# A two-layer block on eight cores: chunk 1's local attention on PSUM banks of its own, and the instruction streams interleaved anew

**Trace summary.** The page is one execution under the profiler, slowest core; times in us unless marked ns, Lnnn a source line. Parts: engine busy times, 40 slices in busy tenths (PEclk is TensorE's granted clock), DMA queues, the critical chain, the costliest instruction groups (busy, mean ns, idle before and its releaser), DMA issues.

```text
span 325.2 us, 5641 instructions; the slowest of 8 cores (317.3 to 325.2 us)
## 1 busy us (share of the span) xinstructions
PE 273.4 (84%) x1745; PEld 222.6 (68%) x1745; DVE 201.6 (62%) x437; ACT 125.0 (38%) x266; POOL 53.7 (17%) x66
## 2 busy tenths in 40 slices
PE   5997679888999999799998536798986897989994
PEld 5843437566879868698697426655875676767894
DVE  1438599895862537755950889678847998413431
ACT  2001442444833757706663040023532333134743
POOL 4105232323111220204111000020000011002133
PEclk9999799999999999999999595955995599887999
DMA  6999930000000013000000000000000000000000
GB/s 129 316 323 288 244 151 2 2 3 1 2 3 0 0 19 46 2 0 2 1 3 0 0 0 0 2 1 0 0 2 1 0 0 4 0 0 2 16 1 19
DMA packets 7242, 12.89 MB, mean 40 GB/s; under 512 B 4023, under 2 KB 6173, under 8 KB 6445
## 3 DMA queue, kind: packets, MB, share of 16 engines
q1 hardware_dynamic: 7213, 12.53, 13.4%
HBM read 12.02 MB, written 0.51 MB: 39 GB/s over the span
## 4 chain that ended last, share of the span: by engine, by line
PE 56%; DVE 22%; issue 11%; ACT 6%; POOL 2%; DVEq 1%; DMA 1%; ACTq 0%; POOLq 0%
PE ps L1136 9%; PE ps L956 6%; PE ps L1074 5%; PE ps L940 5%; PE ps L941 5%; PE ps L1065 3%; DVE shared L548 3%; PE ps L1150 3%; PE ps L974 3%; PE ps L258 3%; DVE shared L473 3%; DVE shared L467 2%; PE ps L218 2%; ACT shared L1327 2%; PE ps L326 1%
## 5 line engine op out<-in xcount | busy, mean ns | idle before, releaser
L1679 DVE TENSOR_TENSOR p_hid<-p_sil,ps 128x256 f32<-128x256 f32 x68 | 27.6, 417 | 24.5 <-ACT p_sil L1327 24.0
L1327 ACT ACTIVATE p_sil<-ps 128x256 f32<-128x256 f32 x68 | 25.4, 383 | 34.0 <-PE ps L941 29.7
L1136 PE MATMUL ps<-shared,w_w 128*128 128x128 f32 x128 | 28.7, 396 | 0.6 <-ACT w_w L1327 0.6
L1136 PEld LDWEIGHTS ps<-shared,w_w 128*128 128x128 f32 x128 | 26.3, 220 | 3.5 <-issue 2.2
L258 PE MATMUL ps<-shared 128*128 128x512 f32 x48 | 26.0, 675 | 2.1 <-ACT shared L399 1.3
L1074 PE MATMUL ps<-w_ident,shared 128*128 128x128 f32 x128 | 17.7, 308 | 8.8 <-DVE shared L1862 8.8
L956 PEld LDWEIGHTS ps<-w_w,p_hid 128*128 128x128 f32 x144 | 20.8, 191 | 6.1 <-issue 4.7
L956 PE MATMUL ps<-w_w,p_hid 128*128 128x128 f32 x144 | 22.1, 278 | 2.3 <-DVE p_hid L1679 2.3
L1074 PEld LDWEIGHTS ps<-w_ident,shared 128*128 128x128 f32 x128 | 17.4, 223 | 9.2 <-issue 9.2
L1327 ACT ACTIVATE shared<-ps 128x256 f32<-128x256 f32 (+4 forms) x28 | 12.4, 478 | 28.7 <-PE ps L974 11.4
L1327 ACT ACTIVATE p_scaled<-ps,p_cw 128x128 f32<-128x128 f32 x68 | 20.9, 367 | 5.2 <-DVE p_cw L2123 3.0
(11 more groups left out here) (234 smaller groups left out, 506.3 us busy)
## 6 DMA issues: line engine op xcount, KB each, us to landing
w_w<-w SPq DMA_DIRECT2D x1, 2304.0 KB
w_w_up<-w_up SPq DMA_DIRECT2D x1, 2048.0 KB
shared<-w_qkv SPq DMA_DIRECT2D x1, 1536.0 KB, 9.5
late<-early_rows SPq DMA_DIRECT2D x1, 1183.0 KB, 12.1
w_w<-w SPq DMA_DIRECT2D x1, 1152.0 KB
w_w_dn<-w_dn SPq DMA_DIRECT2D x1, 1024.0 KB
shared<-w_out SPq DMA_DIRECT2D x1, 512.0 KB, 11.6
w_own_heads<-own_heads SPq DMA_DIRECT2D x1, 256.0 KB
```

Source lines behind the costliest of these rows:

```text
L1136: last = nc.tensor.matmul(state[:, h, :], blocks[:, n, first + h].rearrange("p b n -> p (b n)"), U_[:, n, :, first + h], start=True, stop= ...
L1327: return nc.scalar.activation(out_, in_, func, **kw)
L1679: tt(hid[:, u % RING, :], sil[:, u % RING, :], UP_BANK[u % RING][:, CH:2 * CH], ALU.mult).then_inc(mul, 1)
```

**Starting point.**

| | us |
|---|---|
| median of 2 runs | 328.68 |
| those two runs | 321.9 and 335.47 |
| the profiled execution | 326.73 |
| its span on the slowest core (4) | 325.2 |
| spans of the cores 0 to 7 | 319.6, 322.5, 325.1, 319.6, 325.2, 318.9, 319.3, 317.3 |
| granted TensorE clock, share of 2.4 GHz, on core 4 | 0.903 |
| PE, PEld, DVE, ACT, POOL busy | 273.4, 222.6, 201.6, 125.0, 53.7 |

**Task.**

```python
x = x + L0_attn(L0_cond(x))     # adapter, 16-head attention
x = x + L0_ffn(L0_cond2(x))     # modulated linear, then 8 experts and a shared one
x = x + L1_attn(L1_cond(x))     # the part that the change is about
x = x + L1_ffn(L1_cond2(x))     # generated linear map, norm, 8 experts
```

```python
# L1_cond: "local attention" of the 16 heads of one token among each other
kx = modulated_linear(x, s, k_aff_w, k_aff_b, k_w, k_b).reshape(B, N, 16, 8)
scores = einsum('bnhd,bnjd->bnhj', kx, kx) / sqrt(8)
out = einsum('bnhj,bnjd->bnhd', softmax(scores), kx).reshape(B, N, 128)
out = modulated_linear(out, s, o_aff_w, o_aff_b, o_w, o_b)
# L1_attn, for each token t, head and batch: two 8x8 states and one 8x8 system
h_kk = exp(f_t) * h_kk + outer(beta_t * k_t, k_t)
h_kv = exp(f_t) * h_kv + outer(beta_t * k_t, v_t)
o_t  = solve(h_kk + diag(lambda), q_t) @ h_kv
out  = rmsnorm(o * sigmoid(x @ gate_w1 @ gate_w2)) @ Wo
```

**Modification.**

1. Chunk 1's k stage gets banks 2 and 3: `M_BANK[1]` and `SCORE_BANKS[1]`. Chunk 0 stays on 4 and 5. Banks 2 and 3 are an up and a down bank of the expert units.
2. Four waits are taken out of the program: in `k_x2T(1)` the one on `kept7` of chunk 0, in `k_kx(1)` the one on `span1` of chunk 0, in `m_summed(0)` the one on chunk 1's `q`, and in `s_early` the one on chunk 1's `y1`.
3. The streams are interleaved anew on all engines. All units of mixture 1 now stand ahead of the end of `k_mix(0)`, and chunk 1's k stage up to its softmax and weighting is spread over the m stage of chunk 0. No instruction is added or dropped.

The core of the diff:

```diff
-    M_BANK = S_BANK = ps[:, 4, 0:CH], ps[:, 5, 0:CH]
+    S_BANK = ps[:, 4, 0:CH], ps[:, 5, 0:CH]
+    M_BANK = S_BANK, (ps[:, 2, 0:CH], ps[:, 3, 0:CH])
...
-    SCORE_BANKS = ps[:, 5, 0:OFF * H1], ps[:, 4, 0:OFF * H1]
+    SCORE_BANKS = [[ps[:, bank, 0:OFF * H1] for bank in banks] for banks in ((5, 4), (3, 2))]
...
             pe.wait_ge(acc, END[c] // 2)
-            if c:
-
-                pe.wait_ge(*m_act[c - 1].done(f"kept{PIECES[c - 1] - 1}"))
-            turned(M_BANK[0], acc0[c]).then_inc(k_pe[c]("x2T"), 1)
+            turned(M_BANK[c][0], acc0[c]).then_inc(k_pe[c]("x2T"), 1)
...
-            if c:
-
-                pe.wait_ge(*g_dve[c - 1].done("span1"))
-            else:
+            if c == 0:
                 pe.wait_ge(*su_act.done("uw1"))
...
-            if c == 0:
-                pe.wait_ge(*m_act[-1].done("q"))
-            else:
+            if c:
                 pe.wait_ge(*s_act[c - 1].done("res"))
...
-            pe.wait_ge(*k_dve[-1].done("y1"))
```

and of the lists, two lines of DVE's:

```diff
+            units.to(23)
+            generated_weights()
```

More of the change, by code:

```diff
@@ L1252, in then @@
             k_mix(0, 1, 1)
-            units.to(29)
+            k_x2T(1)
             k_y(0)
-            units.to(30)
+            k_kx(1)
             m_project(0)
-            units.to(32)
+            k_scores(1, 0)
+            k_scores(1, 1)
             m_gate_rank(0)
@@ L1272, in then @@
             m_states(0, 7)
-            k_x2T(1)
-            k_kx(1)
-            k_scores(1, 0)
-            k_scores(1, 1)
             k_mix(1, 0, 0)
@@ L1308, in then @@
             units.to(52)
+            s_znT(1)
             units.flush(2)
-            s_znT(1)
+            units.to(53)
             s_r1(1)
@@ L1521, in then @@
             k_x2T(0)
+            units.to(22)
             k_kxdup(0)
             f_e0(1)
-            units.to(21)
+            units.to(24)
             k_scores(0, 0)
-            units.to(22)
+            units.to(26)
             k_scores(0, 1)
-            units.to(24)
+            units.to(30)
             k_exp(0)
-            units.to(28)
+            units.to(36)
+            units.flush(1)
             k_y2T(0)
-            units.to(30)
+            k_x2T(1)
+            k_kxdup(1)
             m_tanh(0)
@@ L1535, in then @@
             m_planes(0)
-            units.to(32)
+            k_scores(1, 0)
+            k_scores(1, 1)
             m_gate(0)
-            units.to(34)
             m_blocks(0, 0)
-            units.to(36)
             m_blocks(0, 1)
@@ L1543, in then @@
             m_keep(0, 1)
+            k_exp(1)
             m_keep(0, 2)
-            units.flush(1)
             m_keep(0, 3)
@@ L1550, in then @@
             m_keep(0, 7)
-            k_x2T(1)
-            k_kxdup(1)
-            k_scores(1, 0)
-            k_scores(1, 1)
-            k_exp(1)
             k_y2T(1)
@@ L2198, in then @@
             m_key(0)
-            units.to(32)
             m_beta_key(0)
             m_span(0, 0)
-            units.to(33)
             m_added(0, 0)
-            units.to(34)
             m_span(0, 1)
-            units.to(35)
             m_added(0, 1)
-            units.to(36)
+            k_max(1)
+            k_sub(1)
+            k_sum(1)
+            k_probs(1)
+            k_weighted(1, 0, 0)
+            k_weighted(1, 0, 1)
             m_query(0)
-            generated_weights()
+            k_weighted(1, 1, 0)
+            k_weighted(1, 1, 1)
             m_diagonal(0)
-            k_xk(1)
-            next(first, None)
-            next(first, None)
-            k_kx0(1)
-            k_kx(1)
-            k_products(1, 0)
-            k_products(1, 1)
             next(first, None)
@@ L2247, in then @@
             next(first, None)
+            next(first, None)
             k_y1(1)
+            next(first, None)
+            next(first, None)
             next(first, None)
@@ L2253, in then @@
             next(first, None)
+            m_sigmoid(1)
             next(first, None)
-            next(first, None)
-            m_sigmoid(1)
             m_norms(1)
@@ L2259, in then @@
             m_norm_eps(1)
+            next(first, None)
             m_norm_guess(1)
+            m_norm_step(1, "w0")
             next(first, None)
[L2262 removed]
             m_norm_step(1, "a0")
+            next(first, None)
             m_norm_step(1, "c0")
@@ L2271, in then @@
             m_key(1)
+            next(first, None)
             m_beta_key(1)
+            next(first, None)
             m_span(1, 0)
-            m_rhs(0)
-            m_added(1, 0)
+            next(first, None)
+            next(first, None)
+            next(first, None)
+            m_added(1, 0)
+            m_span(1, 1)
+            m_rhs(0)
+            next(back_first, None)
+            m_added(1, 1)
+            next(back_first, None)
+            next(back_first, None)
+            m_query(1)
             next(back_first, None)
@@ L2331, in then @@
             next(second, None)
+            s_weights(0, "ranks")
+            next(second, None)
+            next(second, None)
             units.to(37)
             next(second, None)
+            s_weights(0, "kept")
             next(second, None)
@@ L2336, in then @@
             next(second, None)
-            s_weights(0, "ranks")
-            next(second, None)
-            s_weights(0, "kept")
-            next(second, None)
             s_weights(0, "sum")
+            s_weights(0, "over")
             next(second, None)
@@ L2344, in then @@
             next(second, None)
+            next(second, None)
+            s_weights(0, "weights")
+            next(second, None)
             units.to(40)
-            next(second, None)
-            next(second, None)
-            s_weights(0, "over")
             next(second, None)
@@ L2375, in then @@
             m_outputs(1, 0)
+            m_outputs(1, 1)
             units.to(47)
-            m_outputs(1, 1)
+            m_gate(1)
             units.to(48)
-            m_gate(1)
             s_norm(1)
```

111 lines of the change are left out of this document (42 added, 69 removed).

**Estimate beforehand.** PE was taken to bound stage A and DVE stage B; 9.3 - 14.4 - 3.4 = -8.5 us took the span from 325.2 to about 316.7, the profiled execution to 318.2. With 313.4 from the lower run, the middle was 315.5, range 309.5 to 322.

**Outcome.**

| | before | after |
|---|---|---|
| median of all runs | 326.75 us (10 runs) | **313.07 us** (11 runs) |
| the profiled execution | 326.73 us | 312.89 us |
| its span, slowest core | 325.2 us (core 4) | 311.3 us (core 2) |

The account below looks back on a forecast made before the run.

Parts of the forecast that it names:

- stage A: From 105.4 us to `m_diagonal(0)` at 178.4: bound by PE, to grow by 9.3 us, range +6.5 to +13.
- stage B: From `m_diagonal(0)` to `m_gate(0)`, 57.0 us: bound by DVE, to shrink by 14.4 us, range 12 to 16.
- The chain: From the end of `k_mix(0)` to chunk 0's first states, over DVE, ACT and POOL: 17.0 us before, taken at 16.5.
- the added work: Chunk 1's `k_scores`, `k_x2T(1)` and `k_kx(1)` moving into stage A on PE: taken at 4.9 us together.
- I take 8 idle: DVE's idle time left in stage B: 10.5 us before, less 2.4 and 1.7, plus 1.8, which is 8.2.
- some small gaps between dependent steps open again: In stage B on DVE: gaps that chunk 1's work had filled were to reopen; no size of their own given.
- To `m_diagonal(1)`: From `m_gate(0)` to `m_diagonal(1)`, 8.03 us: the 3.09 us wait and `m_query(1)` go, -3.4 us, or -2.
- Behind it: From `m_diagonal(1)` to the end, 81.8 us: taken as unchanged, between -1 and +1 us.
- larger gain: Rival: the chain to the states shrinks to 15 us and stage B's small gaps don't open; 310 us, chance 0.08.
- Clock in stage A: Rival: PE's clock falls between `m_project(0)` and `k_mix(1)`, costing 4 to 6 us; 319.5 us, chance 0.16.
- Chunk 1's chain: Rival: `k_mix(1)` to `m_summed(0)` becomes the bound, losing 8 us; 323.5 us, chance 0.09 with any other wait.
- Generated weights: Rival: weights landing at 137 us instead of 128.0 block DVE, and stage A grows; slower, chance 0.05.

Follow-up runs that it names:

- e2: The changed kernel with chunk 1's softmax and weighting back behind `m_diagonal(0)` on DVE, and ACT's exponential behind the last `m_keep(0)`: 322.3 us, ratio 0.9984.
- e1: The kernel before the change with banks 2 and 3 for chunk 1 and without the four waits, all streams in the old order: 321.92 us, ratio 0.9963.
- e5: e4 with eleven steps of chunk 0's elimination moved from between the steps of chunk 1's norm to behind `m_added(1, 0)`: 317.41 us.
- e3: The changed kernel with `m_added(1, 1)` and `m_query(1)` behind chunk 0's outputs again, and two pieces of chunk 1's states behind the sum: 312.8 us.
- e4: The changed kernel with the tail of the lists, from chunk 1's sum on, in the order of before: 311.35 us.
- e11: The changed kernel with only `s_early(1)` put back behind unit 48 on PE and unit 47's product ahead of `m_gate(1)` on DVE: 311.32 us.

**Why the prediction was right, and where its sizes were off.**

- **What bounds which stage: right.** PE bounds stage A and DVE stage B. The gain is DVE work that went into an 11.47 us wait; e2 takes it out and loses 9.2 us, and e1, with the banks and without the four waits, gains nothing.
- **Stage A, +9.3, measured +6.5: at the lower bound.** The chain was taken at 16.5 us and is 16.62, the idle time in it at 5.6 and is 5.59, the waits filled ahead of `k_mix(0)` at 1.5 and are 3.19 - 1.50 = 1.7 (before, PE was idle for 3.19 us in the first 32.77). Mis-sized was the term of 0.9 for ACT inside the states: the 64 halves run without a wait, in 14.33 us. Another 1.0 us is no effect of the order: the product ahead of stage A starts at 105.79 on core 4 before, and at 104.80 on core 2 after. The rest, about 0.9, lies in the added work: from that same product on, PE's busy time without `k_mix(1)` grew by 3.7 us and not by 4.9 (68.3 to 72.0), and 0.2 goes the other way (`k_mix(1)` runs for 1.0 us ahead of `m_diagonal(0)`, where I had 0.8 for the last evacuation). Why the added work took less is not shown. `m_diagonal(0)` at 184.90 is just ahead of the 185 to 191 that the prediction named.
- **Stage B, -14.4, measured -17.5: outside my bounds of 12 to 16.** The busy time was right, 34.4 against 33.85. The failed term is the idle one, "I take 8 idle" (8.2); it is 39.50 - 33.85 = 5.65. Gone were all waits of chunk 1's steps for PE and ACT, also those for the projection (0.6) and for ACT's squares (0.5) that I had kept: 5.2 us in sum where I subtracted 4.1. The waits of DVE before, beside those of the earlier trace rows:

```profile
DVE shared L1889 <- ACT shared L1327: 0.5, 1, 0.5
DVE shared L1850 <- ACT shared L1327: 0.4, 1, 0.4
DVE shared L1841 <- ACT shared L1327: 0.4, 1, 0.4
DVE shared L1818 <- PE ps L974: 0.3, 1, 0.3
```

  The wait at `m_gate(0)` was sized at 2.5 and is 3.07. And the step "some small gaps between dependent steps open again" was wrong in its direction: without the waits the gaps were 10.5 - 5.2 - 0.7 = 4.6 us before and are 5.65 - 3.07 = 2.6 after. Chunk 1's norm, which now lies among the steps of the elimination from 199 to 205 us, fills them. e5 shows what they cost when they do open, 3.2 us. `m_gate(0)` came 39.5 us behind `m_diagonal(0)`, ahead of the 41 to 45 named. On the cores of before that kept more clock the stage lost 15.6 to 16.1 us, at the edge of the bounds.
- **To `m_diagonal(1)`: -3.4, measured -3.3, right as a size.** What I missed is that it is worth little: e3 gives it up and ends no later, because the wait it takes from `m_diagonal(1)` it hands to `m_gate(0)`, ahead of chunk 0's s stage. `m_diagonal(1)` starts at 229.13 us, ahead of the 233 to 237 named, for the reasons given at stage A and stage B.
- **Behind it: 0, measured +0.4 on the span.** This is a sum of two things. To `m_gate(1)` it is 36.7 us against 37.9, since PE's sum for chunk 1 took 5.38 us on before's core 4, with clock lost, and takes 3.69. From there to the end it is 45.4 against 43.9, a tail that costs 1.7 us (e4, e11). I had allowed 1.
- **The number.** The terms give 316.7 for the span and it is 311.3; the gain between the two profiles, 13.8 us, lies past the 6.5 to 13 of my own case, at the edge of the "larger gain" rival, one of whose two conditions came true (the gaps did not open) and the other not (the chain took 16.62 us, not 15). The ratio's gain, about 10.8 us, lies inside. That 315.5 stands near 313.07 owes something to my taking the middle between the sum (318.2) and the lower run.
- **The rivals.** *Clock in stage A*: the clock did fall there, and the step "the granted clock is 1.00 up to there" is wrong. Windows of PE around the first states, after its 3.36 us wait:

```profile
165.00:170.00 5.00, 1.37 (x3) 0.60 (x4) 5.00 (x5) 2.85 (x6) 0.00 (x0) 0.82 0.01 2
170.00:175.00 5.00, 5.00 (x24) 5.00 (x24) 3.53 (x3) 4.18 (x7) 0.00 (x0) 0.50 0.01 3
175.00:180.00 5.00, 5.00 (x25) 4.58 (x24) 3.36 (x5) 2.89 (x5) 0.00 (x0) 1.00 0.00 0
```

  It was at the half level (1.2 GHz) for a slice, and the price of 3.4 us did not come: 24 halves of the states ran in 5 us at 0.50, and 25 at 1.00. The Trainium skill, "TensorE: Matmul & The Clock Gate", section "Why this matters for your kernels", warns of just such a gap between bursts; the trace agrees on the clock, and not on the cost, as the states lost nothing. In the tail the clock fell too and there it did cost, but behind waits of PE of 1.75, 1.42 and 0.73 us, with no single long one. *Chunk 1's chain*: up to the sum DVE waited for PE or ACT nowhere in it, so it fell. *Generated weights*: DVE took them at 127.94 us without a wait; it fell.
